# A table of the relations' source nodes, summed with its sides swapped

### Which function is being tuned?

```python
seg = edge_type * n + dst
agg = jax.ops.segment_sum(x[src], seg, num_segments=N_REL * n)
cnt = jax.ops.segment_sum(ones, seg, num_segments=N_REL * n)
mean = agg.reshape(N_REL, n, -1) / jnp.maximum(cnt, 1.0).reshape(N_REL, n, 1)
h1 = jnp.einsum('rni,rio->no', mean, W_rel) + x @ W_root + b_rgcn
```

### What does the change do?

The table is summed as source by relation: the one-hot of the source is stationary, in five blocks of 128 nodes, and the one-hot of the relation (34 columns) moves. PSUM then holds five blocks of 128 by 34 side by side. After the last tile VectorE cuts them to 0 or 1 into SBUF, TensorE turns them by five transposes behind the second step of the next pair, and VectorE copies the turned table out and goes on as before. One semaphore counts one further event for each of these.

```diff
+        hasT = counts[:, 1].rearrange("p g n -> p (g n)")[:, NP * 4 + 4 * TO * R1:NP * 4 + 4 * TO * R1 + NG * R1]
...
-                    sp.wait_ge(S["key_ok"], 1)
+                    sp.wait_ge(S["key_ok"], 2)
...
                 dve.wait_ge(S["c_pe"], NT + 2)
-                dve.tensor_scalar(has[:, 0:512], ps[0:R1, 7, :], 1.0, None, ALU.min)
-                link(dve.tensor_scalar(has[:, 512:NP], ps[0:R1, 2, CW:CW + NP - 512], 1.0, None, ALU.min))
+                dve.tensor_scalar(hasT, ps[:, 7, 0:NG * R1], 1.0, None, ALU.min).then_inc(S["key_ok"], 1)
+                dve.wait_ge(S["key_tp"], 1)
+                dve.tensor_copy(has[:, 0:512], ps[0:R1, 7, :])
+                link(dve.tensor_copy(has[:, 512:NP], ps[0:R1, 2, CW:CW + NP - 512]))
...
                     if part == 0:
-                        pe.matmul(ps[0:R1, 7, :], oh_rr[:, b, :], oh_s[:, b, 0:512], start=False, stop=True, skip_group_check=True)
-                        pe.matmul(ps[0:R1, 2, CW:CW + NP - 512], oh_rr[:, b, :], oh_s[:, b, 512:NP], start=False, stop=True, skip_group_check=True)
+                        for k in range(NG):
+                            pe.matmul(ps[:, 7, R1 * k:R1 * (k + 1)], oh_s[:, b, P * k:P * (k + 1)], oh_rr[:, b, :], start=False, stop=True,
+                                      skip_group_check=True)
...
-                    pair(lo + 1, False)
+                    for i in range(2 * NG):
+                        step(lo + 1, o + i // NG, i % NG)
+                        if i == 1:
+                            sources()
...
+            def sources():
+
+                pe.wait_ge(S["key_ok"], 1)
+                for g in range(NG):
+                    out = ps[0:R1, 7, P * g:P * (g + 1)] if g < 4 else ps[0:R1, 2, CW:CW + P]
+                    ins = pe.transpose(out, hasT[:, R1 * g:R1 * (g + 1)], ident[:])
+                ins.then_inc(S["key_tp"], 1)
+
```

More of the change, by code:

```diff
@@ L1032, in keys @@
             def keys():
-                dve.wait_ge(S["key_tp"], 1)
+                dve.wait_ge(S["key_tp"], 2)
                 dve.tensor_copy(keyT[:].rearrange("p t r -> p (t r)"), ps[:, 3, 0:NG * R1])
@@ L1633, in phase @@
                         pair(it, False)
+            def sources():
[4 more added lines that the diff above has]
+                ins.then_inc(S["key_tp"], 1)
             def keys():
-                pe.wait_ge(S["key_ok"], 1)
+                pe.wait_ge(S["key_ok"], 2)
                 pe.wait_ge(S["acc_out"], 2)
```

### Where does the old version spend its time?

One profiled execution on the slowest core, in us unless ns is written; L12 is line 12 of the kernel. 1 busy time (PEld: TensorE's weight loads), 2 busy tenths in 40 slices (PEclk: granted clock), 3 DMA queues, 4 the chain that ended last, 5 costly groups with the idle time before them and its releaser, 6 DMA issues.

```text
span 2363.0 us, 33949 instructions
## 1 busy us (share of the span) xinstructions
PE 2022.8 (86%) x10920; PEld 1723.1 (73%) x10921; DVE 1218.2 (52%) x2168; ACT 830.6 (35%) x1050; POOL 596.0 (25%) x538
## 2 busy tenths in 40 slices
PE   3998998989999999689999999957778778678885
PEld 3988986758889967489999999944465656647663
DVE  5752224454443655755555555434543776646773
ACT  1222222321222223245445554433330356312763
POOL 0003756610000076434444442007710000000000
PEclk9999999999999999899999999978989889785998
DMA  3555668724445587548878878658820021110111
GB/s 110 159 156 157 176 173 288 248 97 148 151 151 165 159 286 236 171 157 258 265 250 266 262 249 271 219 196 270 269 81 7 14 66 31 40 32 29 56 45 39
DMA packets 203270, 378.38 MB, mean 160 GB/s; under 512 B 18810, under 2 KB 173626, under 8 KB 203176
## 3 DMA queue, kind: packets, MB, share of 16 engines
q1 hardware_dynamic: 170520, 246.23, 32.1%
q0 software_dynamic: 31216, 128.89, 18.0%
q10 hardware_dynamic: 1440, 1.97, 0.2%
HBM read 288.68 MB, written 88.34 MB: 160 GB/s over the span
## 4 chain that ended last, share of the span: by engine, by line
PE 35%; DVE 7%; DMA 5%; issue 5%; ACT 4%; POOL 2%; ACTq 0%; SPq 0%; DVEq 0%; another core or an unknown queue 0%; POOLq 0%
PE ps L1657 19%; PE ps L1855 5%; DMA arena<-in_L_gnn_W_rel 2%; PE ps L1820 2%; POOL arena L491 2%; PE ps L1783 1%; PE ps L1670 1%; PE ps L1891 1%; DMA arena<-U,ix 1%; ACT arena L762 1%; PE ps L1906 1%; PE ps L1489 1%; DVE arena L1302 1%; DVE al L1306 1%; PE ps L1807 1%
## 5 line engine op out<-in xcount | busy, mean ns | idle before, releaser
L1657 PE MATMUL ps<-w_hi,hT_hi 128*128 128x384 f32 x2052 | 722.3, 352 | 48.0 <-DVE hT_lo L1064 16.4
L1657 PE MATMUL ps<-w_lo,hT_hi 128*128 128x384 f32 x2052 | 696.8, 340 | 0.0
L1657 PE MATMUL ps<-w_hi,hT_lo 128*128 128x384 f32 x2052 | 696.6, 339 | 0.0
L1657 PEld LDWEIGHTS ps<-w_hi,hT_hi 128*128 128x128 f32 x2052 | 394.5, 192 | 60.9 <-issue 28.8
L491 POOL DMA_INDIRECT arena<-U,ix x252 | 272.7, 1082 | 495.6 <-DMA U<-arena 378.0
L1657 PEld LDWEIGHTS ps<-w_lo,hT_hi 128*128 128x128 f32 x2052 | 393.8, 192 | 0.1
L1657 PEld LDWEIGHTS ps<-w_hi,hT_lo 128*128 128x128 f32 x2052 | 393.0, 192 | 0.0
L1093 DVE TENSOR_TENSOR w_lo<-arena,w_hi 128x2304 fp32r<-128x2304 f32 x67 | 171.5, 2560 | 148.8 <-ACT w_hi L619 137.7
L571 ACT ACTIVATE arena<-ps 128x384 f32<-128x384 f32 x160 | 78.1, 491 | 482.6 <-PE ps L1657 431.4
L1568 PE MATMUL ps<-arena,onehot 128*128 128x512 f32 x504 | 194.6, 510 | 16.6 <-DMA arena<-U,ix 8.7
L527 POOL DMA_INDIRECT h<-h_d,lidx x68 | 117.5, 1728 | 292.1 <-PE ps L1670 250.2
(11 more groups left out here) (256 smaller groups left out, 2871.0 us busy)
## 6 DMA issues: line engine op xcount, KB each, us to landing
arena<-in_L_gnn_W_rel SPq DMA_DIRECT2D x74, 1152.0 KB, 5.6
U<-arena SPq DMA_DIRECT2D x292, 192.0 KB
arena<-in_L_gnn_W SPq DMA_DIRECT2D x36, 1152.0 KB
U<-z SPq DMA_DIRECT2D x28, 864.0 KB
arena<-rows_d SPq DMA_DIRECT2D x42, 320.0 KB, 3.5
arena<-in_L_gnn_root SPq DMA_DIRECT2D x4, 1152.0 KB
arena<-U,ix POOLq DMA_INDIRECT x252
arena<-in_L_gnn_W_root SPq DMA_DIRECT2D x2, 1152.0 KB
```

Of the source, the lines that this page charges most:

```text
L1657: ins = pe.matmul(acc, l, r[:, j, kt, :], start=(n == 0), stop=(n == 3 * KT - 1))
```

### How long did it take before?

| what | value |
|---|---|
| time, median of three | 2348.77 us (2345.55 to 2357.88) |
| the profiled execution's own time | 2364.8 us |
| its span | 2363.0 us |
| TensorE busy | 2022.8 us (86%) |
| VectorE busy | 1218.2 us (52%) |
| ScalarE busy | 830.6 us (35%) |
| the table's matmuls (84 of 512 and 84 of 128 columns) | from 511.7 to 707.2 us |

### Did it help?

New time over old: 0.9845, so faster.

| | before | after |
|---|---|---|
| median | 2352.06 us (2345.55 to 2357.88, 4 runs) | 2311.89 us (2308.22 to 2319.79, 4 runs) |
| ratio, 95% interval | 1 | 0.9845 (0.9817 to 0.9872) |
| second set, median | 2351.37 us (11 runs) | 2318.85 us (5 runs) |
| second set, ratio | 1 | 0.9870 (0.9849 to 0.9891) |
| span of the profiled execution | 2363.0 us | 2306.4 us |

By the ratios the kernel became faster by 1.3 to 1.6%, which is 31 to 36 us of 2352; the medians themselves lie 40.2 us apart in the first set and 32.5 in the second. The median of the first set lies under the forecast range, that of the second just inside it.

What follows compares the result with a forecast made beforehand. TensorE, busy for the whole 196.5 us of the 84-tile stretch, was taken as the bound. Saving 84 x 0.32 = 27 us, against transposes of 1.2 us and 0 to 2 us for the split, led to 2325 us, range 2318 to 2340.

Steps and rivals of the forecast that it cites:

- TensorE sets the pace there, and a saving reaches the end: First network's layer two, 84 edge tiles: TensorE busy all 196.5 us, VectorE 76.6, so a TensorE saving should reach the end.
- about 0.1 us is lost at each change of the stationary's width between 34 and 128 columns: Old table matmuls: the 128- and 320-column ones take 0.15 and 0.24 us; at the 512-column one's pace, 0.06 and 0.14.
- The size of a tile: Start to start of one edge tile: 0.62 us before, 0.30 forecast, saving 84 x 0.32 = 27 us.
- the unchanged one: The 320-column matmul of each edge tile, beside the five new 34-column ones; put at 0.14 us.
- What is added behind the table: Five float32 transposes, by estimate 1.2 us; VectorE waits for them, and the later weight split costs 0 to 2 us once.
- all else put at nothing: Rest of the program: the prediction names no term for it beside the tile saving and the added table work.
- The rival, that short matmuls don't overlap their loads: 34-column matmuls take 0.13 us each (0.65 for 0.38); with 3 us at transposes adds 26 us: 2375 us; slower 0.03.
- The middle case, that the gaps stay and 10 us are saved: Edge tiles: the gaps stay in the new table and only about 10 us are saved; no chance of its own given.

Runs made afterwards that it cites:

- second set: Kernels before and after, both unchanged, timed again in one set on one chip with the follow-up kernels: 2351.37 and 2318.85 us, ratio 0.9870.

### Why was the prediction right in its mechanism and low in its gain?

**The main cause, as measured.** The change shortened the stretch in which the 84 edge tiles are summed from 195.2 to 166.6 us, in both executions of each kernel, while TensorE was busy for all of it. The gain has two parts. With the old table and only the relation's one-hot widened from 34 to 128 columns, so that no stationary operand there changes width any more, that stretch took 178.5 us: 16.7 of the 28.6 us come from the two changes of width in every tile. The remaining 11.9 come from streaming five times 34 columns where 640 were streamed.

**That TensorE sets the pace there, and a saving reaches the end: right.** TensorE was busy for 195.3 of 195.3 us before and 166.6 of 166.6 after; VectorE kept up with 76.6 and 75.6 us of work.

**That about 0.1 us is lost at each change of the stationary's width between 34 and 128 columns: right for these float16 matmuls.** A tile fell from 0.62 to 0.42 us with equal widths and the same columns, and putting two changes back into the new table, by cutting one block of 128 into two of 64 (one matmul more, 0.03 us), raised it from 0.27 to 0.51 and the time from 2318.85 to 2340.41 us. The trace shows where it goes: with equal widths the load of the next stationary operand starts as the matmul before it starts; with a change it starts 0.14 us later, behind a matmul whose 128 columns take 0.06. It is no rule for every width: float32 transposes with 34 columns stand between products of 128 in the new kernel, and they start 0.18 us behind the product ahead of them, with no loss. The page "TensorEngine Tiling (Array Packing)" of the Trainium skill, section "Key Properties", says that changing the tiling mode drains TensorE. The float16 rows, at about 0.1 us for each change between 34 or 64 and 128 columns, fit such a drain; that these changes are changes of the mode, no run here shows.

**The size of a tile: 0.30 us forecast, 0.27 measured.** The step was "five take about 0.16, then 0.14 for the unchanged one". Five took 0.14, the unchanged one 0.13. The sum came to 27 us for the tiles; the stretch gave back 28.6. The matmuls of 34 columns followed each other every 0.025 to 0.028 us (0.13 and 0.14 for the five of a tile). The page "TensorE: Matmul & The Clock Gate" of the Trainium skill, section "Wait — 56ns, not 53.3ns?", gives a floor of about 25 ns between starts; the trace agrees, with a new load of 128 columns for each.

**What is added behind the table (five transposes and a later split of the weights): right in kind, too dear.** VectorE did wait in order for the transposes, 15.83 us, and the split did come late. But the transposes held TensorE for about half a microsecond where 1.2 were estimated (from no row that the prediction names), and the split ended in time where up to 2 us were feared: the added cost is 0.6 us in all. Together with the tiles, the net gain of the touched work is 28.0 us, 2 to 4 more than was forecast.

**The step that failed: all else put at nothing.** The prediction took the net gain of the touched work, 24 to 26 us, for the whole change of the time. It put the rest of the program at nothing without a reason, and drew the range from the uncertainty of its own terms alone, down to 2318 us. Of the 40.2 us by which the first set's medians differ, 28.0 are the touched work. They alone would have led to 2324 us, inside the range. The other 12.2 us lie, by subtraction, in parts whose work the change leaves as it was, and they took the median to 2311.89. Those parts differ by 6 to 10 us from one execution of the same kernel to the next ahead of the table, and by 7 to 9 behind it. When the same kernel was timed again it came out at 2318.85 against 2351.37, 32.5 us: 7.7 of the 12.2 us had gone, so that much was variation, and that the first set fell outside the range and the second inside was chance. The 4.5 us that were left stay open: the part from the third network on took 614.9 and 615.2 us in the two executions of the new kernel and 621.7 and 619.2 in those of the old one, but it was as short in the old kernel with the widened one-hot (615.0), and no run tells whether the change has to do with it.

**The rival, that short matmuls don't overlap their loads: wrong.** It would have taken 0.13 us for each of the five; they took 0.028. **The middle case, that the gaps stay and 10 us are saved: wrong too.** The first table matmul of a step starts 0.18 us behind the weight product, where it had started 0.27 behind (706.06 to 706.33).

### What carries over to other kernels?

Where small matmuls stand between large ones, read the starts, not the durations: a gap between starts that is longer than the moving columns take, with a load that starts late, is worth a look at the stationary's width. With float16 operands of 34 or 64 columns among 128-wide ones, as here, pad the stationary operand to the neighbours' width, or swap the sides so that the wide operand is the stationary one; padding alone, a change of four lines, brought 16.7 of the 28.6 us in the table's stretch. Look at the load first: the narrow float32 transposes of this kernel had nothing to give back. And before a range is drawn, the spread of the untouched stretches over executions of the same kernel belongs in it, beside the uncertainty of the sum.

### What was not expected of the hardware?

Padding a stationary operand with 94 columns that do no work made the program 15.5 us faster by the ratio. A load of 128 columns that is hidden costs less than a load of 34 that isn't.

Stretches where TensorE is always busy repeat to 0.1 us between executions, while one unchanged kernel reached that stretch at 511.7 us in one execution and at 502.1 in the next. On the way there in the first one, two pauses of 3.48 and 2.46 us, with TensorE at about half its pace between them (0.32 against 0.17 us a product), lie in a patch that took some 11 us more than in every other execution.
